# Two unread 16-bit products behind each group's look-ups in three graph-attention stages

**Profiler page.** The page is one execution under the profiler, slowest core; times in us unless marked ns, Lnnn a source line. Parts: engine busy times, 40 slices in busy tenths (PEclk is TensorE's granted clock), DMA queues, the critical chain, the costliest instruction groups (busy, mean ns, idle before and its releaser), DMA issues. The chain is left out here.

```text
span 18676.9 us, 357130 instructions
## 1 busy us (share of the span) xinstructions
PE 12586.5 (67%) x89676; PEld 11774.4 (63%) x89677; DVE 12350.6 (66%) x40180; ACT 7630.6 (41%) x23224; POOL 10240.5 (55%) x10138
## 2 busy tenths in 40 slices
PE   0211358677777677777677776477777768888887
PEld 0111137577777577777667766367777757777776
DVE  8979977588888588888711111268888745555554
ACT  0000136355555355555444443045555524444442
POOL 1643630366666366666467776356666635555553
PEclk8555666698998788888899998588888868888876
DMA  0000000211111422222477776322212422222223
GB/s 7 1 17 1 2 6 0 56 48 47 48 47 47 39 49 48 47 48 47 44 231 242 242 244 195 29 53 48 48 48 48 45 49 76 77 76 76 76 74 53
DMA packets 569423, 1251.07 MB, mean 67 GB/s; under 512 B 197214, under 2 KB 232372, under 8 KB 567348
## 3 DMA queue, kind: packets, MB, share of 16 engines
q0 software_dynamic: 353280, 764.27, 19.8%
q1 hardware_dynamic: 215220, 478.93, 7.4%
HBM read 994.07 MB, written 248.40 MB: 67 GB/s over the span
## 5 line engine op out<-in xcount | busy, mean ns | idle before, releaser
L823 POOL DMA_INDIRECT e0f_rows<-table,e0f_idx x1856 | 1821.9, 982 | 1851.1 <-ACT e0f_idx L838 953.4
L1821 POOL DMA_INDIRECT e_rows<-kv_rows,e_idx x1856 | 1833.8, 988 | 1689.1 <-PE e_sum_ps L1947 880.0
L823 POOL DMA_INDIRECT e_rows<-table,e_idx x1856 | 1802.8, 971 | 1254.2 <-issue 568.6
L823 POOL DMA_INDIRECT e0b_rows<-table,e0b_idx x1856 | 1827.7, 985 | 1118.7 <-issue 547.9
L1436 POOL DMA_INDIRECT e_rows<-h_rows,e_idx x1856 | 1806.8, 973 | 888.4 <-issue 539.8
L1538 DVE TENSOR_TENSOR gat_acc<-gat_acc,e_sum_ps 128x128 f32 x464 | 133.4, 288 | 1749.7 <-PE e_sum_ps L1505 1741.5
L942 DVE CUSTOM_DVE_ANT_0 e0f_junk<-e0f_es_ps,e0f_far 128x512 bf16<-128x512 f32 x1856 | 1204.2, 685 | 129.6 <-ACT e0f_far L853 62.2
L942 DVE CUSTOM_DVE_ANT_0 e_junk<-e_es_ps,e_far 128x512 bf16<-128x512 f32 x1856 | 1204.1, 685 | 114.0 <-ACT e_far L853 57.2
L942 DVE CUSTOM_DVE_ANT_0 e0b_junk<-e0b_es_ps,e0b_far 128x512 bf16<-128x512 f32 x1856 | 1204.2, 685 | 113.3 <-PE e0b_es_ps L898 64.0
L913 PE MATMUL e0f_sum_ps<-e0f_rows,e0f_hot 128*128 128x132 f32 x3712 | 612.5, 314 | 665.0 <-DVE e0f_rows L981 664.6
L913 PE MATMUL e0b_sum_ps<-e0b_rows,e0b_hot 128*128 128x132 f32 x3712 | 634.7, 322 | 597.0 <-DVE e0b_rows L981 596.5
(11 more groups left out here) (528 smaller groups left out, 35770.2 us busy)
## 6 DMA issues: line engine op xcount, KB each, us to landing
kv_rows<-e_both SPq DMA_DIRECT2D x403, 528.0 KB
e_raw<-in_edge_attr SPq DMA_DIRECT2D x403, 256.0 KB
e_raw<-in_edge_attr_n SPq DMA_DIRECT2D x403, 256.0 KB
e0f_rows<-table,e0f_idx POOLq DMA_INDIRECT x1856
e0b_rows<-table,e0b_idx POOLq DMA_INDIRECT x1856
e_rows<-h_rows,e_idx POOLq DMA_INDIRECT x1856
e_rows<-table,e_idx POOLq DMA_INDIRECT x1856
e_rows<-kv_rows,e_idx POOLq DMA_INDIRECT x1856
```

The source lines that it names most:

```text
L823: nc.gpsimd.indirect_dma_start(rows[:, r, j, :], None, table[:, :], bass.IndirectOffsetOnAxis(ap=idx[:, r, j:j + 1], axis=0)).then_inc(s_r ...
L1821: nc.gpsimd.indirect_dma_start(rows[:, r, j, :], None, kv[:, :], bass.IndirectOffsetOnAxis(ap=idx[:, r, j:j + 1], axis=0)).then_inc(s_rows ...
```

**Old kernel.**

| | before |
|---|---|
| profiled execution | 18678.59 us (span 18676.9 us) |
| TensorE matmul busy | 12586.5 us (67%) |
| VectorE busy | 12350.6 us (66%) |
| three attention stages, first to last look-up | 3517 to 6295, 6472 to 9241, 12248 to 14992 us |
| granted TensorE clock 3600 to 6200 us | 0.90 |
| granted TensorE clock 6700 to 9300 us | 0.87 |
| granted TensorE clock 12300 to 14900 us | 0.89 |
| VectorE busy 3600 to 6200 us | 2130.98 of 2600 us |
| TensorE matmul busy 3600 to 6200 us | 1980.59 of 2600 us |

**Computes.**

```python
h = (x @ W).reshape(n, H, C_OUT)                 # H = 4, C_OUT = 32
e_src = jnp.sum(h * a_src[None], -1)
e_dst = jnp.sum(h * a_dst[None], -1)
e = jax.nn.leaky_relu(e_src[src] + e_dst[dst], SLOPE)
m = jax.ops.segment_max(e, dst, num_segments=n)
ex = jnp.exp(e - m[dst])
denom = jax.ops.segment_sum(ex, dst, num_segments=n)
att = ex / denom[dst]
msg = h[src] * att[:, :, None]
out = jax.ops.segment_sum(msg, dst, num_segments=n)
```

**Modification.** Two products in `look_up`.

Behind the four look-ups of a group TensorE makes two 16-bit products of a 128 x 128 constant with another one repeated three times (384 columns). They write columns 128 to 511 of the same bank of `look_ps`, which nobody reads. The signal that the look-ups are done now comes from the second of these products.

```diff
                     for j in range(G):
-                        mm = pe.matmul(looked_up(r)[:, j, :], hot_t[:, r % U, j * P:(j + 1) * P], look[:, r % U, :],
-                                       start=True, stop=True)
+                        pe.matmul(looked_up(r)[:, j, :], hot_t[:, r % U, j * P:(j + 1) * P], look[:, r % U, :],
+                                  start=True, stop=True)
+
+                    for _ in range(2):
+                        mm = pe.matmul(look_ps[:, r % 2, 128:512], const["next_h"][:, :],
+                                       const["before_h"][:, :].unsqueeze(1).to_broadcast([P, 3, P]), start=True, stop=True)
                     mm.then_inc(s_look, 1)
```

**After the run.** The kernel needs nearly the same time, 0.25% less.

The changed kernel took 18656.39 us against 18719.76 us of the kernel before, medians of eight runs each. The ratio, estimated from all runs and not from the two medians (whose quotient is 0.9966), is 0.9975, with a 95% interval of 0.9964 to 0.9986. Measured a second time, on another occasion, the two stood at 18696.08 us (11 runs) and 18712.35 us (27 runs): 0.9992, interval 0.9981 to 1.0003. The two intervals overlap from 0.9981 to 0.9986, that is at 26 to 36 us of gain.

The account below looks back on a forecast made before the run. VectorE was taken to bound the attention stages. About 50 us back from rarer early clock falls, against 17 to 35 us of cost behind the turns, gave about 30 us less: 18685 us, range 18590 to 18780.

Parts of the forecast that it names:

- What bounds the stages: Attention stages: VectorE bounds most of a pass; two products of 0.32 us fit TensorE's 0.77 us wait in full-clock groups, free.
- The cost: Group behind each loop turn: products lie on TensorE's path, 0.1 to 0.2 us for each of 174 passes, 17 to 35 us.
- The clock: Three attention stages: the fall to 1.2 GHz at the loop's turn mostly remains; falls before the turn become rarer.
- the idle stretch at the turn: TensorE's idle 4.26 us where the loop goes back, once per eight groups: said to shorten by about 0.4 us.
- the price of an early fall: Clock falls before the turn: avoiding them in half of 174 passes at 0.6 us each gives back about 50 us.
- their sum of about 30 us: Whole kernel: about 50 us given back and 17 to 35 us of cost, together about 30 us less, 18685 us.
- about 100 us: Loop turns in the attention stages: keeping the clock up through every turn would give about 100 us more.

**Why the prediction was right in direction, near in size by luck, and wrong in one price.**

**What bounds the stages.** The prediction said that VectorE bounds the loop and that TensorE waits for the messages in most groups, so that two products of 0.32 us are free there. That held. With two products of 384 columns behind each group's look-ups the third group of a pass in the first stage kept 0.07 us of a mean wait of 0.73 us and took 5.34 us instead of 5.37; the fourth kept 0.85 of 1.23 us and its time.

**The cost.** It was put at 0.1 to 0.2 us per pass in the group behind the turn of the loop, 17 to 35 us in sum. The group behind the turn itself did not grow (5.74 to 5.75 us in the first stage); the second one did, by 0.11, 0.03 and 0.01 us in the three stages: 57 x 0.15 = 9 us. With four products per group instead of two, the second group grew by 0.22, 0.19 and 0.42 us over the kernel before, 47 us, and the kernel took 18705.04 us, against 18712.35 of before measured beside it (ratio 1.0002).

**The clock.** The prediction said that the fall at the turn would stay and that early falls within the pass would become rarer. Both held in the count: in the three stages the falls went from 109, 141 and 130 to 65, 87 and 90, and the half-clock time from 1897 to 1401 us, while the turn kept its fall in nearly every pass. It is the added columns that take the falls away: with the same two products at 8 columns the falls were 112, 135 and 139 and the time 18715.25 us against 18712.35 of before. One detail did not hold: the idle stretch at the turn was to get about 0.4 us shorter, but in the mean over a stage it grew from 5.27, 4.48 and 4.38 us to 5.69, 5.03 and 4.51, as the group ahead of it now runs at full clock in most passes.

**The step that failed** is the price of an early fall: half of 174 passes at 0.6 us, 50 us. The 0.6 us was read from VectorE's wait for the late mask (32.8 us in 54 waits). That wait belongs to the half-clock group behind the turn, not to the early falls: it stayed at 32.5 us when the early falls went, and fell to 1.2 us when 24 more products filled TensorE's wait at the turn.

What an early fall cost went by its place in the pass (counted from the traces' clock records and the starts of VectorE's message products). In the first stage many lay right before the turn, where TensorE then waits 4 us or more for VectorE, and the stage gained nothing when they went (2775.6 and 2780.9 us in two traces before, 2776.6 and 2778.0 after). In the second stage they also lay in the sixth and fifth group. Passes with a fall in the sixth took 5.28 us there and those without 5.23, so the 21 falls that went (one was left) gave 1 us. Passes with a fall in the fifth took 5.77 us there and those without 5.24: 0.53 us, the only place with nearly the price of the prediction. But there the falls did not become rarer (26 and 22 in two traces before, 30 and 23 after). They came later, 1.39 us behind the start of the message product ahead of them instead of 0.75 (medians; 1.36 and 0.76 in the second traces), and passes with one then took 5.37 us. That made the fifth group go from 5.48 to 5.30 us: 57 x 0.18 = 10 us, most of the 12 us that this stage gained. In the third stage the fifth group went from 5.35 to 5.25 us, about 6 us, with falls fewer (35 to 21) and cheaper (0.24 to 0.08 us). Why the falls come later, and so cost less, was not tested. Gain and cost were both overstated, so it is luck that their sum of about 30 us came out between the two measured gains.

**The main cause of the measured outcome**: the added columns take away about 40% of the clock falls, nearly all from places where half-clock time costs little, make the falls in the fifth group of the second stage cheap, and leave the one fall per pass that does cost. The stages gained 17 us in the mean of two traces each (8290.5 to 8273.6 us). With the turn filled as well, by 24 more products, the group behind it lost 0.35 us in each of the three stages, the stages lost another 57 us, and the kernel took 18613.52 us against 18709.75 of before measured beside it, a ratio of 0.9954 (0.9936 to 0.9971). The prediction had put that at about 100 us: it took the whole wait of 0.6 us per pass as the price, and the group got shorter by 0.35.

**What stays open.** By the medians the first comparison gave 63 us of gain (by its ratio of 0.9975, 47 us) and the second 16 us; the traces of the three stages account for 17. Two later stages whose code is the same in both kernels moved by as much as the change is worth. The last attention stage moved between traces of one kernel (3385.3 and 3373.9 us after). The stage that sums edges took 2609.0 and 2614.9 us before and 2625.9 and 2627.9 after, about 2626 with the products 8 columns wide, but 2607.9 with four products and 2603.7 with the turn filled: it repeated for one kernel, so a shift of about 15 us that comes with the program, and against the gain, is not excluded. Whether the gain beyond 17 us is scatter was not settled.

**What to carry to other kernels.**

Price a slow clock by who waits for TensorE in that very group, not by the share of time at half clock: in the second stage of the kernel before, passes with an early fall took 0.53 us longer in the fifth group and 0.05 in the sixth, with equally long stretches at half clock. Products that keep the clock up are free where TensorE waits anyway, and were worth most here where its longest wait ends in work that others wait for: 24 of them at the turn alone took 38 us off the three stages, two in every group 17 us. Where the gain is 0.1% and a stage with unchanged code moves by 0.1% of the whole, compare the stages in two traces of each kernel before believing a ratio.

**What the runs showed of the hardware that was not expected.**

The clock fell without a long wait. In the kernel before, in one pass that ends near 4946 us, the clock fell at 4941.3 us; TensorE's longest wait in that pass ahead of the fall was 1.51 us, and it was busy for 4.14 of 6 us up to 4940; stretches of 6 us, same columns as in the result:

```profile
4934.00:4940.00 6.00, 4.14 (x36) 4.05 (x36) 5.69 (x23) 4.11 (x14) 4.22 (x6) 1.00 0.16 46
4940.00:4946.00 6.00, 5.48 (x35) 5.48 (x35) 3.15 (x13) 2.39 (x7) 4.29 (x5) 0.72 0.23 59
```

With two products per group such falls before the turn became rare. Filling the turn without them left 331 falls in the three stages, after 380, and many of them in other groups of the pass.

Every record of the granted clock in these traces is 0.5 or 1.0. The Trainium skill says the same in "TensorE: Matmul & The Clock Gate", section "What's actually happening", of three kernels measured for it: their traces held two settings of the gate and none between. The traces here agree.

26 products of 384 columns in a row, each with its weight load, took 4.38 us, one of them 0.326 us in the median, so they start (4.38 - 0.326) / 25 = 0.162 us apart. The same page of the Trainium skill, section "Back-to-back issue gap", gives N / 2.4 + 2.5 ns for the gap of an isolated product at full clock, 162.5 ns for 384 columns by that formula, and says that a stream of products with weight loads goes below it at large N. Here the stream keeps to the formula.
